# Two-layer graph attention on one core: score row spread by transfers, features evacuated by two engines, bias moved to the residual

### What is the reference?

```python
def layer0(x, adj):
    h = x @ W.T + b_W
    a1, a2 = a_vec[:128], a_vec[128:]
    e = (h @ a1)[:, None] + (h @ a2)[None, :] + b_a[0]
    e = jnp.where(e > 0, e, 0.2 * e)
    attention = softmax(jnp.where(adj > 0, e, -9e15), axis=1)
    return attention @ h

def layer1(x, adj):
    H = x @ W_fc + b_fc
    scores = (H @ w_att[:128])[:, None] + (H @ w_att[128:])[None, :] + b_att
    return softmax(jnp.where(adj > 0, scores, -1e9), axis=1) @ H

x = layernorm(x + layer0(x, adj))
x = layernorm(x + layer1(x, adj))
```

### What does the change do?

The spread of the score row leaves TensorE and ScalarE: after chunk 7 and after chunk 15 TensorE transposes 32 columns of scores at a time, VectorE copies these rows (they lie in the `codes` tile), one transfer stores them to memory and a second reads them back to all 128 partitions. Even chunks of h are evacuated by VectorE, odd ones by ScalarE, both as plain copies; GpSimd adds the bias to the residual x of each tile instead. The comparison, signs and codes of tile 0 move behind the exponents, the masks of tile 0 from group 2 to group 3. The constants come in another order: the score weights wait for two loads, not three, and the bias scores are multiplied two chunks later. The load of each adjacency quarter of tile 0 is issued one chunk later. The squares of the second layer's weights go to another tile.

```diff
...
                 sp.dma_start(x_in[:, c % XSLOTS].rearrange("p (k e) d -> p k (e d)", e=2), x_chunks[c]).then_inc(
                     x_in_landed[c % XSLOTS], 16)
 
-            load_x(0)
-            load_x(1)
-            for c in range(2, CHUNKS):
+            def spread_scores(h):
+                rows = slice(h * ROWS, (h + 1) * ROWS)
+                sp.wait_ge(scores_copied, h + 1)
+                sp.dma_start(scores_dram[rows], score_rows[0:ROWS, h, :]).then_inc(scores_stored, 16)
+                sp.wait_ge(scores_stored, 16 * (h + 1))
+                sp.dma_start(s2_row[:, 2 * h * CH:2 * (h + 1) * CH],
+                             scores_dram[rows].rearrange("(o k) f -> o (k f)", o=1).to_broadcast([P, 2 * CH])).then_inc(
+                    scores_landed[h], 16)
+
+            for c in range(CHUNKS):
                 load_x(c)
-                if c % 3 == 2 and c // 3 < QUARTERS:
-                    q = c // 3
+                if c % 3 == 0 and 3 <= c <= 12:
+                    q = c // 3 - 1
                     sp.dma_start(adj_in[:, q, :], adj_v[0, 0, :, q, :]).then_inc(adj_landed[q], 16)
+            spread_scores(0)
             for dst, src in ((w1_sb[:, :], w1), (b1_row[:, :], b1.to_broadcast([P, D])),
                              (wdst_row[:, :], watt[:, D:2 * D].to_broadcast([P, D]))):
                 sp.dma_start(dst, src).then_inc(later_in, 16)
...
                 sp.wait_ge(h1_made, t + 1)
                 sp.dma_start(row(xh_dram, t), xh[:, b, :]).then_inc(xh_stored[b], 16)
 
+            spread_scores(1)
             for q in range(QUARTERS):
                 feed(q, 1)
             turn_words(0)
...
         @block.scalar
         def _(act):
             for dst, src, landed in (
-                (eye_sb[:, :], eye, eye_in), (w0_sb[:, :], w0, const_in), (a12_sb[:, :], a12, const_in),
-                (b0_sb[:, :], b0_col, const_in), (h_rhs[:, 0:D], w0t, w0t_in),
+                (eye_sb[:, :], eye, eye_in), (h_rhs[:, 0:D], w0t, w0t_in), (w0_sb[:, :], w0, const_in),
+                (a12_sb[:, :], a12, const_in), (b0_sb[:, :], b0_col, bias_in),
                 (b0_row[:, :], b0.to_broadcast([P, D]), bias_in), (ba_sb[:, :], ba.to_broadcast([P, 1]), bias_in),
             ):
                 act.dma_start(dst, src).then_inc(landed, 16)
...
                     act.wait_ge(h_done, c - XBUFS + 1)
                 nc.scalar.copy(xT_sb[:, c % XBUFS, :], xT_ps[c % 2]).then_inc(xT_copied, 1)
 
-            def copy_s2(c):
-                act.wait_ge(s2_done, c + 1)
-                nc.scalar.copy(s2_row[:, c * XC:(c + 1) * XC].rearrange("p (k i e) -> p k e i", k=XT // 2, e=2),
-                               s2_ps[c % 2].rearrange("p (k e i) -> p k e i", k=XT // 2, e=2)).then_inc(s2_copied, 1)
+            def copy_h(c):
+                act.wait_ge(s12_made, c + 1)
+                nc.scalar.copy(h_all[:, c * XT:(c + 1) * XT, :].rearrange("p (n k) d -> p n k d", n=2),
+                               h_ps(c % 2)[:, :, :, 0:D]).then_inc(h_out_act, 1)
 
             def make_present(q, n, u=0):
                 t = 2 * u + n
...
                 nc.scalar.activation(edges[:, q, :].bitcast(I8), s2_row[:, q * CH:(q + 1) * CH], ACT.Sign,
                                      bias=neg_thr[:, ds(t, 1)]).then_inc(signs_made, 1)
 
-            for c in range(CHUNKS):
-                copy_xT(c)
-                if c >= 4:
-                    copy_s2(c - 4)
-                if c % 3 == 0 and c >= 6:
+            for c in range(CHUNKS + 3):
+                if c < CHUNKS:
+                    copy_xT(c)
+                if c >= 3 and c - 3 not in h_on_dve:
+                    copy_h(c - 3)
+                if c % 3 == 0 and 6 <= c < CHUNKS:
                     make_present(c // 3 - 2, 0)
             nc.scalar.activation(veps[:, :], sig_bias[:, 0:1], ACT.Exp)
-            for c in range(CHUNKS - 4, CHUNKS):
-                copy_s2(c)
 
             act.wait_ge(bias_ready, 1)
             nc.scalar.activation(v[:, 0, :], s12[:, :, 1], ACT.Exp, bias=cst[:, 3:4])
             nc.scalar.activation(v[:, 1, :], s12[:, :, 1], ACT.Exp, bias=cst[:, 4:5], scale=SLOPE).then_inc(exp_out, 1)
-            act.wait_ge(s2_copied, CHUNKS)
-            make_signs(2, 0)
-            make_signs(3, 0)
 
             def copy_acc(n, u=0):
                 t, b = 2 * u + n, n % 2
...
                     act.wait_ge(rows_in, 1)
                     nc.scalar.activation(alpha[:, :], zM[:, :], ACT.Exp)
                     nc.scalar.activation(beta[:, :], zlow[:, :], ACT.Exp).then_inc(rows_out, 1)
+                    act.wait_ge(scores_landed[1], 16)
+                    make_signs(2, 0)
+                    make_signs(3, 0)
                 for make, q, tile in flags_beside[n]:
                     make(q, tile)
             make_signs(3, 3)
...
                 dve.wait_ge(h_done, c + 1)
                 nc.vector.tensor_copy(
                     s12[:, c * XT:(c + 1) * XT, :].rearrange("p (n k) c -> p n k c", n=2),
                     h_ps(c % 2)[:, :, :, D:D + 2]).then_inc(s12_made, 1)
-                nc.vector.tensor_tensor(
-                    h_all[:, c * XT:(c + 1) * XT, :].rearrange("p (n k) d -> p n k d", n=2), h_ps(c % 2)[:, :, :, 0:D],
-                    b0_row[:, :].unsqueeze(1).unsqueeze(1).to_broadcast([P, 2, 2, D]), ALU.add).then_inc(h_out, 1)
+                if c in h_on_dve:
+                    nc.vector.tensor_copy(h_all[:, c * XT:(c + 1) * XT, :].rearrange("p (n k) d -> p n k d", n=2),
+                                          h_ps(c % 2)[:, :, :, 0:D]).then_inc(h_out_dve, 1)
+
+            def largest_h(c):
+                wait_h(dve, c)
+                nc.vector.tensor_reduce(chunk_max[:, c:c + 1],
+                                        h_all[:, c * XT:(c + 1) * XT, :].rearrange("p k d -> p (k d)"), AX.X, ALU.max,
+                                        apply_absolute_value=True).then_inc(hmax_in, 1)
+
+            def copy_scores(h):
+                dve.wait_ge(scores_turned, h + 1)
+                nc.vector.tensor_copy(score_rows[0:ROWS, h, :].rearrange("k (p e) -> k p e", e=2),
+                                      score_ps[h][0:ROWS, 0:2 * P].rearrange("k (e p) -> k p e", e=2)).then_inc(
+                    scores_copied, 1)
 
             def thresholds(first, last):
                 nc.vector.tensor_scalar(neg_thr[:, first:last], s12[:, first:last, 0], cst[:, 9:10], None, ALU.add)
...
                 nc.vector.scalar_tensor_tensor(of[:, 0], of[:, 1], 2, of[:, 0], ALU.logical_shift_left,
                                                ALU.bitwise_or).then_inc(pairs_made, 1)
                 dve.wait_ge(pairs_made, t + 1)
+                if n == 0:
+                    dve.wait_ge(scores_stored, 16 * 2)
                 if n >= 2:
                     dve.wait_ge(words_turned[b], 16 * (u + n // 2))
                 nc.vector.scalar_tensor_tensor(codes[:, b, :].bitcast(U32), of[:, 0, 0], 4, of[:, 0, 1],
...
 
             for c in range(CHUNKS):
                 take_h(c)
-                dve.wait_ge(h_out, c + 1)
-                nc.vector.tensor_reduce(chunk_max[:, c:c + 1],
-                                        h_all[:, c * XT:(c + 1) * XT, :].rearrange("p k d -> p (k d)"), AX.X, ALU.max,
-                                        apply_absolute_value=True).then_inc(hmax_in, 1)
-                if c == 0:
+                if c >= 1:
+                    largest_h(c - 1)
+                if c == 2:
+                    dve.wait_ge(bias_in, 16 * BIASES)
+                    dve.wait_ge(small_done, 2)
+                    nc.vector.tensor_tensor(cst[:, 8:9], small_ps[:, 2:3], ba_sb[:, 0:1], ALU.add).then_inc(
+                        h_rhs_ready, 1)
+                    dve.wait_ge(h_rhs_ready, 2)
+                    nc.vector.tensor_tensor(cst[:, 9:10], small_ps[:, 3:4], cst[:, 8:9], ALU.add).then_inc(
+                        h_rhs_ready, 1)
+                    nc.vector.memset(ones[:, :], 1.0).then_inc(h_rhs_ready, 1)
                     dve.wait_ge(s12_made, 1)
                     dve.wait_ge(h_rhs_ready, 4)
                     thresholds(0, XT)
-                if c in (10, 12):
-                    dve.wait_ge(h_added, 1)
-                    dve.wait_ge(s2_copied, CHUNKS // 2)
-                    half = c // 2 - 5
-                    nc.vector.tensor_scalar(edges[:, half, :], s2_row[:, half * CH:(half + 1) * CH], thr[:, 0:1],
-                                            NEG_BYTE, ALU.is_gt, ALU.add).then_inc((branch_half, branch_made)[half], 1)
-            dve.wait_ge(branch_half, 1)
+                if c == CHUNKS // 2 + 2:
+                    copy_scores(0)
+            copy_scores(1)
+            largest_h(CHUNKS - 1)
+
 
 
             steps = [0]
...
             scaled_denominators((0, 1))
             denominators((0, 1))
             row_exponents()
+            make_branch(0)
+            make_edges_low(0)
             for n in range(NG):
```

(97 more changed lines are left out.)

### What does the profiler show before the change?

How to read it: one execution, slowest core, us unless ns; L and a number is a source line. 1 busy time by engine, 2 the same in 40 slices (tenths; PEclk the granted TensorE clock), 3 DMA queues, 4 the chain that set the end, 5 groups by cost and what they waited for, 6 DMA issues and landing times.

```text
span 1488.1 us, 36363 instructions
## 1 busy us (share of the span) xinstructions
PE 1442.9 (97%) x12874; PEld 1269.7 (85%) x12874; DVE 1222.7 (82%) x2796; ACT 923.5 (62%) x853; POOL 257.3 (17%) x327
## 2 busy tenths in 40 slices
PE   8669999999999999999999999999999999999998
PEld 7557888888888888888888888888788888888886
DVE  5989898888888889888888888877777777777775
ACT  6999888888888888888888888863001000010000
POOL 0002121212212122121222212121110001000010
PEclk9889999999999999999999999999999999999999
DMA  8579999999999999999999999951211111111110
GB/s 274 176 244 351 338 353 345 330 353 339 337 346 314 360 329 362 340 324 357 339 345 327 352 332 350 318 152 51 64 55 56 59 53 55 55 54 58 53 55 23
DMA packets 173626, 348.85 MB, mean 234 GB/s; under 512 B 78752, under 2 KB 124448, under 8 KB 140832
## 3 DMA queue, kind: packets, MB, share of 16 engines
q1 hardware_dynamic: 172592, 348.24, 71.8%
q10 hardware_dynamic: 1008, 0.26, 0.1%
HBM read 302.32 MB, written 29.36 MB: 223 GB/s over the span
## 4 chain that ended last, share of the span: by engine, by line
PE 90%; DVE 5%; ACT 2%; DMA 1%; issue 1%; POOL 1%; ACTq 0%; DVEq 0%; POOLq 0%
PE psum L1156 57%; PE psum L1246 30%; PE psum L1171 1%; ACT present L475 1%; PE psum L1124 1%; PE psum L1209 1%; DMA adj_in<-in_adj 1%; DVE masks L789 0%; PE psum L1165 0%; DMA b_sb<-in_b_col 0%; ACT edges L483 0%; PE psum L1112 0%; DVE edges L699 0%; DVE scratch L264 0%; DVE edges L690 0%
## 5 line engine op out<-in xcount | busy, mean ns | idle before, releaser
L1156 PE MATMUL psum<-wts_neg,masks 128*128 128x258 f16 x3968 | 883.3, 274 | 0.0
L1156 PE MATMUL psum<-wts_pos,masks 128*128 128x258 f16 x3968 | 883.2, 273 | 0.0
L475 ACT ACTIVATE present<-adj_in,sig_bias 128x2048 fp8e3<-128x2048 int32 x256 | 503.9, 1991 | 3.2 <-issue 1.9
L1156 PEld LDWEIGHTS psum<-wts_pos,masks 128*128 128x128 fp8e4 x3968 | 387.4, 98 | 50.2
L1156 PEld LDWEIGHTS psum<-wts_neg,masks 128*128 128x128 fp8e4 x3968 | 386.2, 97 | 51.2
L1246 PE MATMUL psum<-s_row,masks 128*128 128x258 f16 x3584 | 412.5, 273 | 2.9 <-DVE masks L789 2.9
L1246 PEld LDWEIGHTS psum<-s_row,masks 128*128 128x128 fp8e4 x3584 | 349.7, 98 | 55.5 <-issue 3.4
L1072 POOL TENSOR_TENSOR veps<-mv,eps 128x1 f32<-128x1 f32 x128 | 152.1, 1189 | 1145.9 <-DVE mv L845 1145.9
L789 DVE TENSOR_SCALAR masks<-words 128x1024 uint16<-128x1024 uint16 x768 | 269.1, 419 | 76.0 <-DMA words<-codes 37.7
L483 ACT ACTIVATE edges<-s_row,neg_thr 128x2048 int8<-128x2048 f32 x128 | 255.1, 1994 | 54.7 <-DVE codes L704 54.7
L632 ACT ACTIVATE acc<-psum,scale_first 128x258 f32<-128x258 f32 x64 | 30.5, 477 | 402.9 <-PE psum L1246 396.4
(11 more groups left out here) (146 smaller groups left out, 884.9 us busy)
## 6 DMA issues: line engine op xcount, KB each, us to landing
adj_in<-in_adj SPq DMA_DIRECT2D x256, 1024.0 KB, 6.8
words_dram<-words SPq DMA_DIRECT2D x64, 256.0 KB, 6.2
present<-words_dram SPq DMA_DIRECT2D x64, 256.0 KB, 2.6
xh_dram<-scratch SPq DMA_DIRECT2D x64, 128.0 KB, 6.3
masks<-in_x SPq DMA_DIRECT2D x16, 256.0 KB, 4.4
x_res<-in_x SPq DMA_DIRECT2D x64, 64.0 KB, 5.8
x_res<-xh_dram SPq DMA_DIRECT2D x64, 64.0 KB, 1.8
out<-scratch SPq DMA_DIRECT2D x64, 64.0 KB, 1.6
```

What stands on the lines that cost most here:

```text
L475: nc.scalar.activation(present[:, q, :].bitcast(FLAG), adj_in[:, q, :], ACT.Sigmoid, bias=sig_bias[:, 0:1], scale=64.0, saturate=False).th ...
L1156: last = nc.tensor.matmul(acc_ps[b][kind][:, 0:COLS], stationary(masks[:, b, kind], j), wts[:, j, :], start=(n == 0), stop=(n == TILES - 1))
```

### How fast was the old version?

| what | value |
|---|---|
| median of 3 runs | 1488.68 us |
| the profiled execution's own time, its span | 1489.88 us, 1488.1 us |
| busy over the span: TensorE, VectorE, ScalarE, GpSimd | 97%, 82%, 62%, 17% |
| chain that ended last: TensorE's share | 90% |
| 0 to 10 us: busy TensorE, VectorE, ScalarE; GB/s moved | 3.10, 0.19, 2.65; 229 |
| 20 to 30 us | 10.00, 8.12, 9.70; 308 |
| 40 to 50 us | 9.04, 9.28, 8.39; 173 |
| 60 to 70 us | 2.15, 10.00, 9.97; 232 |
| 90 to 100 us | 7.29, 9.19, 10.00; 148 |
| 500 to 555.2 us: busy TensorE, VectorE, ScalarE, GpSimd | 55.20, 49.13, 49.38, 13.13 |
| 500 to 555.2 us: mean busy share of the transfer engines, GB/s | 1.03, 335 |
| issue to landing of the residual x (64 KB), least/median/most | 2.2/5.8/8.6 us |
| issue to landing of an adjacency quarter (1 MB), median | 6.8 us |

### What did the forecast say?

TensorE was taken to set the end, with transfers and ScalarE nearly full. Reductions 7 us earlier, mostly given back, with ScalarE's 3 us counting, left net 3 to 5 us: 1484.7 us, range 1479 to 1491.

### Did it help?

About level: a run takes 0.32% more time than it did.

| kernel | median of the timed runs | profiled run, its span | ratio to before, 95% interval |
|---|---|---|---|
| before | 1488.93 us (6 runs) | 1489.88, 1488.1 us | |
| after | 1493.82 us (1492.43 to 1494.88, 6 runs) | 1494.22, 1492.4 us | 1.0032 (1.0019 to 1.0045) |

The change made the kernel 4.9 us slower. The chain of waits of the kernel after, 0 to 165 us (start us, us, what), shows the prologue; its counterpart is the earlier trace rows. The profile names tiles by the memory that they share: `masks<-in_x` is the load of a chunk of x, `codes` holds the score rows, and an ACT line without a tile is the load of ScalarE's function table.

A forecast was written before the change was run, and what follows sets the result against it.

The forecast's parts named there:

- the landing of the second half: Prologue, after the last chunk: the 2 MB second half of the score row is stored and spread by about 44 us.
- The pace becomes about 1.34 us a chunk: Feature chunks: from 1.77 us each to about 1.34 us, or the pace of 8.4 MB of x and adjacency loads.
- maxima at 34 to 36 us: End of the chunk phase: the reductions behind the last chunk come at 34 to 36 us, 7 us earlier.
- the shorter wait for the score weights: Start of the chunk phase: the shorter constants chain gives about 1 us.
- 2 us for the store and about 7 us for the spread: After the last chunk: price of writing the score row's second half and spreading it, done at about 44 us.
- Presents of tile 1 at about 48 us, 3 us earlier: ScalarE in the prologue: presents follow two signs (4 us), starting at about 48 instead of 51 us; these 3 us count.
- Adjacency loads pushed back: Prologue: 4 MB of spread delay tile 1's adjacency loads, which had idle transfer time there before; no separate size given.
- GpSimd's addition absorbed: Steady stretch: one 0.5 us addition a tile ahead of the inverse deviation, absorbed by VectorE's about 1.5 us of slack.
- the prediction's way to slower: Steady stretch: addition waits for its residual load, delaying normalisation 0.2 us in each of 62 tiles, 1497 us; slower overall 0.18.

The follow-up runs named there:

- that kernel: The kernel after, with the second half of the score row read from the first half's scores and spread right behind the first spread; 1497.19 us, ratio 1.0052.

### Why was the prediction wrong?

It forecast 1484.7 us, a gain of 3 to 5 us, range 1479 to 1491; the kernel took 1493.82 us against 1488.93.

The main cause is the spread of the score row by two transfers, with the order of tile 0 that goes with it: that part alone, without the two-engine evacuation and the bias on the residual, took 1493.8 us against 1487.8 us for the kernel before in the same series, the whole loss. The forecast lost its gain at the landing of the second half: it was put at 44 us and came at 51.8 us. In the trace ScalarE's two signs of tile 0 (comparisons of the score row, 3.9 us) wait for it and then run last, the presents of tile 1 (flags made from the adjacency, ScalarE's next work) start at 57.08 us instead of 52.02, and tile 0 ends 6.2 us late.

How much of the total hangs on which step is shown only in part. With the second half landed early (read from other scores, so with another output), the signs back in ScalarE's idle time and the second-layer constants loaded first, the presents started at 51.8 us and tile 0 ended only 0.9 us late, yet the kernel took 1492.8 us, 4.9 us more than before, as the kernel after did. Only with VectorE's old order besides did it take 1490.5 us, 2.0 us more than before. So the four steps together are worth about 3 us of the 5. Measured one on top of the other, the signs' place was worth 3.7 us and VectorE's order 2.3 us. The two-engine evacuation with the bias, alone in the kernel before, cost 3.7 us too, by another wait; the costs of the parts overlap.

Point by point:

- **"The pace becomes about 1.34 us a chunk", maxima at 34 to 36 us.** The forecast had the feature chunks, and with them the maxima behind the last chunk, 7 us earlier. This step failed first. The work was removed as forecast, but the maxima came at 41.3 us, 1.0 us earlier. TensorE waited 2.9 us for the last small constant (14.25 us), which the moved bias product needs; behind that stall its granted clock was 0.50 from 14 to 20 us, and two chunks took 2.6 us each; and it waited 1.9 us in all for copies of ScalarE. The prediction priced the shorter wait for the score weights, not the longer one for the biases and no clock. With the bias product four chunks later TensorE stood as long (2.8 us) for a chunk of x, but its clock stayed at 1.00 and the maxima came at 37.9 us; the total stayed at 1493.6 us.
- **"2 us for the store and about 7 us for the spread".** The spread was right (7.20 us). The store took 3.88 us behind 2 MB that were under way, against 1.46 us for the first half. The landing came 7.8 us later than forecast: 6 us of that from the chunk phase, 2 from the store.
- **Presents of tile 1 at about 48 us, 3 us earlier.** They came at 57.1 us. The sum, landing at 44 us and 4 us of signs, priced the signs rightly; it lacks the load of the function table, 1.3 us, which stands between signs and presents (before, that load started at 50.7 us and the presents at 52.0, not at 51). By the measured terms it is 51.8 + 3.9 + 1.3 = 57.0 us. Before, the signs ran free, while ScalarE waited for VectorE; behind the landing they are on ScalarE's path in full.
- **Adjacency loads pushed back.** They ended no wait of ScalarE there. The small loads behind the spread mattered instead: issued behind 4 MB the second-layer constants took 13.3 us to land, and that kernel took 1497.2 us. In the kernel after, behind 2 MB, they held TensorE for 2.9 us, of which 1.2 us reached ScalarE, still ahead of its wait for the landing.
- **Tile 0's codes in group 1 and its masks in group 3.** Beside the groups of scaled weights VectorE makes the codes (packed flags) and masks of the first tiles; their new order was not priced at all. VectorE idles 2.3 us and 2.2 us for ScalarE and then makes masks for 2.8 us ahead of the codes of tile 1, which start at 81.4 us instead of 75.0. With the landing repaired, the old order was worth 2.3 us, 1.3 us of it at the end of tile 0. The masks of tile 0 one group later in the kernel before cost 1.0 us, not told apart from nothing.
- **GpSimd's addition absorbed.** Right: the distance of the two kernels is 5.5 us at tile 4 and 5.4 us at tile 56. Near 138 us the addition did stand for its load, and VectorE 1.1 us for the deviation behind it, as the prediction's way to slower has it, but the distance did not grow. The strongest way to slower was named wrongly; the loss lies in the prologue.

Still open: some 2 us of the kernel with all four steps (1490.49 us, interval 0.4 to 3.3 us above before). Its trace gains 0.4 us at tile 0 and is 1.0 us late at the end; the 1.4 us between arise around the stalls of TensorE between 142 and 167 us and between the layers. In the first stretch TensorE waits 3.8 us for a copy of ScalarE (3.4 us before) and 1.4 us for a normalised tile of VectorE, a wait that neither the kernel before nor the kernel after has. Nor is it shown why two kernels whose tile 0 ended 3.1 and 5.3 us earlier in the trace than in the kernel after (the bias scores later; the three repairs without the old order) were at most 1 us faster in the median. With one trace each, of runs up to 3.4 us off their medians, the scatter of the prologue itself is unknown.

### What carries over to other kernels?

Before work is moved off a busy engine onto transfers, find what can start only when they land, and where its time was hidden before: 4 us that ran in idle time can become 4 us on the path. Price a round trip through memory from the last input (here 11 us after the last chunk), and look at what is issued behind it on the same queue. A reordering of constants moves a wait to the last one in the new order; name it. And repair one step at a time in the median as well as in the trace: here a trace put right at tile 0 still left the total 4.9 us high.

### What did the runs show of the hardware?

A small store is not a fixed price. 16 KB landed in 1.46 us on a quiet queue (9 to 43 GB/s moved around it) and in 3.88 us while 2 MB were being spread. The Trainium skill, page "DMA: Bandwidth & Descriptors", section "Anatomy of one DMA — SWDGE (gpsimd) path", puts the fixed cost of a transfer whose descriptors GpSimd writes at about 2 us, most of it the receipt of the last write. The two stores here went another way, through a hardware queue (`hardware_dynamic` in the profile), and their numbers lie on either side of that.

After a stall TensorE's granted clock can fall, and whether it did differed between the traces, at a cost as large as the effects looked for. Behind a stall of 2.9 us in the chunk phase the kernel after ran at 0.50 (1.2 GHz) from 14 to 20 us; with the bias scores four chunks later, behind one of 2.8 us, it ran at 1.00, and the two chunks that followed took 1.4 and 1.5 us instead of 2.6 each. Later in the run it was the other way round. Stretches of 10 us of the kernel after (core busy times, then the granted clock, share and GB/s of transfers):

```profile
...
150.00:160.00 10.00, 7.29 (x51) 5.86 (x52) 7.13 (x17) 8.64 (x8) 3.72 (x4) 0.83 1.09 366
1045.00:1055.00 10.00, 8.16 (x72) 6.67 (x70) 7.21 (x23) 2.21 (x6) 1.47 (x4) 1.00 0.20 55
1055.00:1065.00 10.00, 8.94 (x81) 7.82 (x82) 8.11 (x26) 0.74 (x2) 0.74 (x2) 1.00 0.25 67
...
```

and of the kernel with the bias scores four chunks later:

```profile
...
150.00:160.00 10.00, 10.00 (x66) 7.83 (x67) 7.24 (x16) 8.81 (x7) 3.17 (x3) 0.71 1.05 360
1045.00:1055.00 10.00, 7.09 (x61) 5.82 (x60) 7.31 (x23) 0.74 (x2) 1.48 (x4) 0.92 0.29 79
1055.00:1065.00 10.00, 10.00 (x83) 8.39 (x82) 7.09 (x23) 0.74 (x2) 1.48 (x4) 0.91 0.18 48
...
```

The kernel after kept 1.00 (2.4 GHz) through the 2.9 us stall between the layers, the other ran part of the 20 us there at the lower level (0.92 and 0.91). The kernel after comes out of that stall 1.4 us nearer to the kernel before (whose clock was 0.83 there), the other only 0.1 us nearer. That is part of how 3.1 us gained at tile 0 became 0.6 us of span. With one trace each it isn't shown whether this belongs to the kernel or changes from run to run.
